# Another opening of the first batch in a gated cross- and self-attention layer: loads counted by use on two queues, four banks for the first row maxima, and transposes moved in the second loop

## The diff under test

The constants are loaded on two queues, SyncE's (x, context, Wk, bk, identity, bq, Wq) and ScalarE's (key rows, Wv, bv, bo, gate, Wo), and four semaphores count them by use, where one semaphore counted all eleven. TensorE begins with K, in two banks that the turned scores use later, then X, Q and V. The fill of the query slab is gone (all its rows that are read are written by later loads); the two fills of the key slab wait for the key rows alone, and on ScalarE the K split stands ahead of the fill. The 32 first row maxima go in turn through four banks, two of which belong to the turned scores. In self-attention, five tasks get another place: V from 0B to 0A, X1 from 1B to 1C, W0 from 1C to 2A, W1 from 2B to 2C, Y0 from 6B to 6C.

```diff
--- before.py
+++ after.py
@@ -128,6 +128,9 @@
     ps_s, ps_t, ps_o, ps_m = banks
 
     consts = sem("consts")
+    k_consts = sem("k_consts")
+    q_consts = sem("q_consts")
+    key_loaded = sem("key_loaded")
     gp_set = sem("gp_set")
     gate_ready = sem("gate_ready")
     gbo_ready = sem("gbo_ready")
@@ -202,6 +205,10 @@
             elif kind == "m" and not (last and i == 3):
                 yield kind, i, 4 * b + i + 1
 
+    def first_bank(i):
+
+        return (ps_s, ps_t)[i % 4 // 2][:, i % 2, :]
+
     PLACES = [(k, place) for k in range(16) for place in "AB"]
     ORDER = [t for place in PLACES for t in TASKS.get(place, [])]
 
@@ -242,20 +249,16 @@
             sp.dma_start(ctx_sb[:, :], ctxT[bass.ds(b, 1)].rearrange("o p t -> p (o t)")).then_inc(ctx_loaded, 16)
 
         load_x(0, True)
-        for dst, src in ((ident, identity), (wk_sb, wk), (wv_sb, wv)):
-            sp.dma_start(dst[:, :], src).then_inc(consts, 16)
-        sp.dma_start(key_init[:, :, :], key_rows).then_inc(consts, 16)
-        for dst, src in ((wq_sb, wq), (wo_sb, wo)):
-            sp.dma_start(dst[:, :, :], src.rearrange("(h p) n -> p h n", p=P)).then_inc(consts, 16)
-        for dst, src in ((bq_sb, bq), (bk_sb, bk)):
-            sp.dma_start(dst[:, :], src).then_inc(consts, 16)
-        for dst, src in ((bv_sb, bv), (bo_sb, bo), (gate, g_xattn)):
-            sp.dma_start(dst[:, :], src.partition_broadcast(P)).then_inc(consts, 16)
+        for dst, src in ((wk_sb, wk), (bk_sb, bk)):
+            sp.dma_start(dst[:, :], src).then_inc(k_consts, 16)
+        for dst, src in ((ident, identity), (bq_sb, bq)):
+            sp.dma_start(dst[:, :], src).then_inc(q_consts, 16)
+        sp.dma_start(wq_sb[:, :, :], wq.rearrange("(h p) n -> p h n", p=P)).then_inc(q_consts, 16)
         side["gate load"](sp)
 
         def load_pack(b, p, first=False):
             if first and p == 0:
-                sp.wait_ge(slabs_set, 3)
+                sp.wait_ge(slabs_set, 2)
             if p == 0:
                 for split in (k_hi_ready, k_lo_ready):
                     sp.wait_ge(split, 2 * b + 2)
@@ -379,9 +382,11 @@
         add_bias(B - 1)
 
     def scalar(act):
-        act.wait_ge(consts, 16 * 11)
-        act.activation(gate[:, :], gate[:, :], ACT.Tanh).then_inc(gate_ready, 1)
-        side["gate"](act)
+        act.dma_start(key_init[:, :, :], key_rows).then_inc(key_loaded, 16)
+        act.dma_start(wv_sb[:, :], wv).then_inc(consts, 16)
+        for dst, src in ((bv_sb, bv), (bo_sb, bo), (gate, g_xattn)):
+            act.dma_start(dst[:, :], src.partition_broadcast(P)).then_inc(consts, 16)
+        act.dma_start(wo_sb[:, :, :], wo.rearrange("(h p) n -> p h n", p=P)).then_inc(consts, 16)
 
         def task(kind, i, b, first=False, ps=None):
             ps = bank(kind, i) if ps is None else ps
@@ -434,12 +439,19 @@
                     side["scalar"](act, k)
 
 
+        act.wait_ge(k_consts, 16 * 2)
+        for i in range(2):
+            task("K", i, 0, True, ps=ps_t[:, i, :])
+        act.wait_ge(key_loaded, 16)
         act.copy(k_slab[:, 1::2, :], key_init[:, 1:2, :].broadcast_to([P, HEADS // 2, T])).then_inc(slabs_set, 1)
         for i in range(2):
             task("X", i, 0)
+        act.wait_ge(q_consts, 16 * 3)
         for i in range(2):
-            task("K", i, 0, True)
             task("Q", i, 0, True)
+        act.wait_ge(consts, 16 * 5)
+        act.activation(gate[:, :], gate[:, :], ACT.Tanh).then_inc(gate_ready, 1)
+        side["gate"](act)
         task("m", 3, 0, True)
         body(0, first=True)
         with act.Fori(1, B - 1) as b:
@@ -513,7 +525,8 @@
             dve.wait_ge(s_ready, 16 * n + i + 1)
             if i == 0 and not first:
                 dve.wait_ge(m_turned, n - 1)
-            dve.tensor_reduce(row_max[:, par, t, c:c + 1], ps_s[:, i % S_BANKS, :], AX.X, ALU.max).then_inc(max_done, 1)
+            ps = first_bank(i) if first else ps_s[:, i % S_BANKS, :]
+            dve.tensor_reduce(row_max[:, par, t, c:c + 1], ps, AX.X, ALU.max).then_inc(max_done, 1)
 
         def body(b, first=False, last=False):
             for k in range(16):
@@ -535,18 +548,21 @@
                     side["vector"](dve, k)
 
         statistics(0, True)
+        dve.wait_ge(key_loaded, 16)
+        dve.tensor_copy(k_slab[:, 0::2, :], key_init[:, 0:1, :].broadcast_to([P, HEADS // 2, T])).then_inc(slabs_set, 1)
         normalize(0, True)
 
-        dve.wait_ge(consts, 16 * 11)
-        dve.tensor_copy(q_slab[:, :, :], key_init[:, 0:1, :].broadcast_to([P, SLABS, T])).then_inc(slabs_set, 1)
-        dve.tensor_copy(k_slab[:, 0::2, :], key_init[:, 0:1, :].broadcast_to([P, HEADS // 2, T])).then_inc(slabs_set, 1)
+        dve.wait_ge(k_consts, 16 * 2)
+        for i in range(2):
+            task("K", i, 0, ps=ps_t[:, i, :])
+        dve.wait_ge(q_consts, 16 * 3)
+        for i in range(2):
+            task("Q", i, 0)
+        dve.wait_ge(consts, 16 * 5)
+        for i in range(2):
+            task("V", i, 0, True)
         dve.wait_ge(gate_ready, 1)
         dve.tensor_scalar(gated_bo[:, :], bo_sb[:, :], gate[:, 0:1], None, ALU.mult).then_inc(gbo_ready, 1)
-        for i in range(2):
-            task("K", i, 0)
-            task("Q", i, 0)
-        for i in range(2):
-            task("V", i, 0, True)
         for n in range(2):
             for c in range(HP):
                 for t in range(QT):
@@ -560,8 +576,6 @@
         tail["vector"] = task
 
     def tensor(pe):
-        pe.wait_ge(consts, 16 * 11)
-
         def task(kind, i, b, prev, ps=None):
             if prev is not None:
                 for s, v in freed(*prev):
@@ -625,11 +639,15 @@
             i = 4 * c + t
             if i == 0:
                 pe.wait_ge(pack_loaded[p], PACK_LOAD * (b + 1))
-            if not (first and i < S_BANKS):
+            ps = first_bank(i) if first else ps_s[:, i % S_BANKS, :]
+            if first:
+                if n > 0 or i >= 4:
+                    pe.wait_ge(max_done, 16 * n + i - 4 + 1)
+            else:
 
                 last = i - S_BANKS if i >= S_BANKS else i + (16 - i - 1) // S_BANKS * S_BANKS - 16
                 pe.wait_ge(max_done, 16 * n + last + 1)
-            pe.matmul(ps_s[:, i % S_BANKS, :], q_slab[0:96, 2 * p + c // 2, t * P:(t + 1) * P],
+            pe.matmul(ps, q_slab[0:96, 2 * p + c // 2, t * P:(t + 1) * P],
                       k_slab[0:96, HP * p + c, :], start=True, stop=True).then_inc(s_ready, 1)
 
         def exp_scores(b, p, c, h, first=False):
@@ -640,6 +658,9 @@
                 pe.wait_ge(m_loaded[p % 2], MAX_LOAD * (2 * b + p // 2 + 1))
             if not (first and i < T_BANKS):
                 pe.wait_ge(exp_done, 64 * b + i - T_BANKS + 1)
+            else:
+
+                pe.wait_ge(max_done, 32 - T_BANKS + i + 1)
             pe.matmul(ps_t[:, i % T_BANKS, :], k_slab[0:100, HP * p + h, c * P:(c + 1) * P],
                       q_slab[0:100, 2 * p + h // 2, :], start=True, stop=True).then_inc(st_ready, 1)
 
@@ -678,12 +699,20 @@
                 if last:
                     side["tensor"](pe, k, had)
 
-        for kind, i in (("X", 0), ("X", 1), ("K", 0), ("Q", 0), ("K", 1), ("Q", 1), ("V", 0), ("V", 1)):
-            in_turn(kind, i, 0)
+        pe.wait_ge(k_consts, 16 * 2)
+        for i in range(2):
+            task("K", i, 0, None, ps=ps_t[:, i, :])
+        pe.wait_ge(q_consts, 16 * 3)
+        for kind in "XQ":
+            for i in range(2):
+                in_turn(kind, i, 0)
+        pe.wait_ge(consts, 16 * 5)
+        for i in range(2):
+            in_turn("V", i, 0)
         for n in range(2):
             for c in range(HP):
                 for t in range(QT):
-                    max_scores(n, n, c, t, 0, n == 0)
+                    max_scores(n, n, c, t, 0, True)
             if n == 0:
                 in_turn("m", 3, 0)
         body(0, first=True)
@@ -824,8 +853,8 @@
             eng.wait_ge(s, v)
 
 
-    TASKS = {(0, "B"): ["V"], (0, "C"): ["X0"], (1, "B"): ["X1"], (1, "C"): ["W0"], (2, "B"): ["W1"],
-             (3, "C"): ["Q0"], (4, "A"): ["N"], (4, "C"): ["K"], (5, "C"): ["Q1"], (6, "B"): ["Y0"],
+    TASKS = {(0, "A"): ["V"], (0, "C"): ["X0"], (1, "C"): ["X1"], (2, "A"): ["W0"], (2, "C"): ["W1"],
+             (3, "C"): ["Q0"], (4, "A"): ["N"], (4, "C"): ["K"], (5, "C"): ["Q1"], (6, "C"): ["Y0"],
              (7, "A"): ["Y1"], (7, "C"): ["L"]}
     AHEAD = {"X": 1, "K": 1, "Q": 1, "V": 0, "W": -1, "Y": -1, "L": -1, "N": -2}
     PLACES = [(u, place) for u in range(UNITS) for place in "ABC"]
```

## What the kernel has to compute

```python
x = x + tanh(g_xattn[0]) * cross_attention(layernorm(x), ctx, ctx, Wq, bq, Wk, bk, Wv, bv, Wo, bo)   # 16 heads of 16
x = x + tanh(g_ffn[0])  * ffn(layernorm(x), ...)

def ffn(X):
    nx = rmsnorm(X, g1)
    X = X + attention(nx)             # 4 heads of 64, one K and one V shared by all heads
    nx = rmsnorm(X, g2)
    return X + shared(nx) + top_2_of_8_experts(nx)
```

## Baseline

| | |
|---|---|
| median of 3 runs | 1272.92 us |
| profiled execution, its own time | 1273.47 us |
| its span in the trace | 1271.6 us |
| TensorE matmul, busy share of the span | 90% |
| VectorE | 72% |
| ScalarE | 54% |
| chain that ended last: TensorE, VectorE, DMA | 71%, 12%, 5% |
| TensorE busy, 0 to 30 us | 10.80 us, granted clock 1.00 |
| TensorE busy, 30 to 57 us | 21.94 us, granted clock 0.50 |
| VectorE busy, 30 to 57 us | 21.14 us |
| TensorE busy, 760 to 800 us (self-attention) | 39.33 us, granted clock 1.00 |

### Profiler output for the unedited kernel

One profiled execution on the slowest core, in us unless ns is written; L12 is line 12 of the kernel. 1 busy time (PEld: TensorE's weight loads), 2 busy tenths in 40 slices (PEclk: granted clock), 3 DMA queues, 4 the chain that ended last, 5 costly groups with the idle time before them and its releaser, 6 DMA issues.

```text
span 1271.6 us, 23924 instructions
## 1 busy us (share of the span) xinstructions
PE 1145.9 (90%) x6640; PEld 728.6 (57%) x6641; DVE 911.2 (72%) x2077; ACT 686.2 (54%) x1531; POOL 328.1 (26%) x544
## 2 busy tenths in 40 slices
PE   3899999999999999989889999999989989999970
PEld 1344554545454544534356666666668778888860
DVE  4777868786767777765366798888885756666656
ACT  2166656565666666555645666666654524444430
POOL 1000101010100101004333357564443304444440
PEclk9599999999999999998999999999998999999995
DMA  4413323332323322332102443444448433333329
GB/s 111 90 27 76 66 55 83 67 92 55 73 58 89 67 63 71 67 89 70 54 18 108 142 158 108 157 165 159 156 157 293 154 82 101 98 102 95 103 83 380
DMA packets 68822, 134.82 MB, mean 106 GB/s; under 512 B 13216, under 2 KB 37152, under 8 KB 68768
## 3 DMA queue, kind: packets, MB, share of 16 engines
q1 hardware_dynamic: 61088, 112.05, 31.3%
q0 software_dynamic: 6528, 17.90, 3.9%
q10 hardware_dynamic: 1152, 4.19, 0.8%
HBM read 61.16 MB, written 40.98 MB: 80 GB/s over the span
## 4 chain that ended last, share of the span: by engine, by line
PE 71%; DVE 12%; DMA 5%; ACT 4%; issue 4%; SPq 3%; DVEq 0%; POOL 0%; ACTq 0%; POOLq 0%
PE at_ps_s L632 11%; PE at_ps_o L655 9%; PE at_ps_s L1990 8%; PE at_ps_t L643 6%; DVE xa_row_max L516 6%; PE at_ps_o L1248 3%; PE at_ps_t L1234 3%; PE at_ps_m L1978 3%; PE at_ps_m L1265 2%; PE at_ps_m L1198 2%; PE at_ps_m L612 2%; PE at_ps_m L1210 2%; PE at_ps_m L579 2%; PE at_ps_s L1265 2%; PE at_ps_m L1929 2%
## 5 line engine op out<-in xcount | busy, mean ns | idle before, releaser
L516 DVE TENSOR_REDUCE xa_row_max<-at_ps_s 128x1 f32<-128x512 f32 x512 | 329.7, 685 | 146.0 <-PE at_ps_s L632 144.9
L412 ACT ACTIVATE xa_probs<-at_ps_t 128x512 f32<-128x512 f32 x512 | 285.2, 597 | 187.9 <-PE at_ps_t L643 186.7
L632 PE MATMUL at_ps_s<-xa_k_slab,xa_q_slab 96*128 96x512 f32 x512 | 248.6, 492 | 20.8 <-DMA xa_q_slab<-xa_q_lo 9.3
L643 PE MATMUL at_ps_t<-xa_q_slab,xa_k_slab 100*128 100x512 f32 x512 | 210.9, 416 | 0.4 <-ACT xa_probs L412 0.4
L632 PEld LDWEIGHTS at_ps_s<-xa_k_slab,xa_q_slab 96*128 96x128 f32 x512 | 100.3, 196 | 185.5 <-DVE xa_row_max L516 151.6
L655 PE MATMUL at_ps_o<-xa_probs,xa_v_aug 128*32 128x512 f32 x1024 | 137.3, 608 | 1.1 <-ACT xa_probs L412 0.9
L333 POOL TENSOR_TENSOR xa_tick<-xa_tick 128x1 f32<-128x1 f32 x40 | 7.7, 192 | 451.3 <-PE at_ps_o L655 372.6
L643 PEld LDWEIGHTS at_ps_t<-xa_q_slab,xa_k_slab 100*128 100x128 f32 x512 | 97.7, 192 | 24.1 <-ACT xa_probs L412 11.8
L1762 ACT ACTIVATE mo_s_act<-at_ps_s 128x256 f32<-128x256 f32 x72 | 27.7, 385 | 102.5 <-PE at_ps_s L1990 102.5
L1234 PEld LDWEIGHTS at_ps_t<-xa_ident,sa_probs 128*128 128x128 f32 x512 | 58.8, 144 | 33.2 <-issue 22.9
L1501 POOL DMA_INDIRECT rows_x_scratch<-ro_x_rows,mo_slots x64 | 71.6, 1118 | 19.4 <-issue 19.4
(11 more groups left out here) (226 smaller groups left out, 2391.4 us busy)
## 6 DMA issues: line engine op xcount, KB each, us to landing
mo_x_tiles<-rows_x_scratch SPq DMA_DIRECT2D x72, 129.0 KB, 2.1
xa_k_slab<-xa_k_hi SPq DMA_DIRECT2D x128, 64.0 KB, 2.4
xa_q_slab<-xa_q_hi SPq DMA_DIRECT2D x64, 128.0 KB, 2.4
ro_x_rows<-sa_xn SPq DMA_DIRECT2D x16, 512.0 KB, 4.1
mo_y_in<-rows_y_scratch SPq DMA_DIRECT2D x16, 512.0 KB, 8.6
mo_stage<-in_w13T SPq DMA_DIRECT2D x9, 512.0 KB, 3.6
xa_xt<-in_x SPq DMA_DIRECT2D x8, 512.0 KB, 3.4
xa_k_slab<-xa_k_lo SPq DMA_DIRECT2D x64, 64.0 KB, 2.3
```

The lines of the kernel that those rows point to most:

```text
L412: act.activation(probs[:, i % 8, :], ps_t[:, i % T_BANKS, :], ACT.Exp, scale=DK ** -0.5).then_inc(exp_done, 1)
L516: dve.tensor_reduce(row_max[:, par, t, c:c + 1], ps_s[:, i % S_BANKS, :], AX.X, ALU.max).then_inc(max_done, 1)
L632: pe.matmul(ps_s[:, i % S_BANKS, :], q_slab[0:96, 2 * p + c // 2, t * P:(t + 1) * P], k_slab[0:96, HP * p + c, :], start=True, stop=True). ...
L643: pe.matmul(ps_t[:, i % T_BANKS, :], k_slab[0:100, HP * p + h, c * P:(c + 1) * P], q_slab[0:100, 2 * p + h // 2, :], start=True, stop=True ...
```

## A guess before measuring

The prediction took a serial chain to bound the opening, then VectorE's row maxima, then a TensorE with almost no idle in self-attention. Its sum was 1272.9 - 8.7 - 4.4 - 3 = 1256.8 us, range 1251 to 1262.5.

## On the chip

Run time went down by 0.67%.

The changed kernel takes 1263.51 us, the median of 4 runs (1262.66 to 1268.27), against 1273.03 us for the kernel before, the median of 4 runs (1272.62 to 1275.52). The ratio is 0.9933, with a 95% interval of 0.9915 to 0.9951: faster by 0.5 to 0.85%. The forecast was 1256.8 us with a range of 1251 to 1262.5, so the direction was right and more than a third of the expected gain did not come.

What follows compares the result with a forecast made beforehand.

Steps and rivals of the forecast that it cites:

- The four banks: First row maxima: four banks let VectorE reduce back to back, saving 0.29 us on most of 16 pairs, 4.4 us in all.
- the moved tasks of the self-attention loop: Self-attention: moving Y behind the scores hides most of TensorE's wait, about 0.5 us per batch in seven batches, 3 us.
- The early start: Before the steady loop: keys and fills start when their own loads land; first score near 20.7 us instead of 29.37, 8.7 saved.
- The loads: Opening: keys and fills no longer wait for the slowest of eleven constants, which landed at 12.23 us.
- The K split: Opening: K would be split by about 9 us.
- The fill: Opening, ScalarE: its key fill would be over by about 12.4 us and x copied by 13.5.
- Q: Opening: with x copied by 13.5 us, Q would be split by about 17.
- From the Q split to the first score: End of the opening: from Q split at about 17 us to the first score near 20.7, key parts hidden behind Q.
- stays at its lower level there or rises: First row maxima: TensorE's clock stays at its lower level or rises; VectorE is the limit either way.
- The later slab loads: After the opening: later slab packs and the row-maximum load shift too, landing about 2 us before the loop wants them.
- The way to slower: Self-attention: later residual add delays TensorE's transposes 2 to 3 us in seven batches, costing 18, ending near 1278; slower 0.03.

## Review

### Why the prediction was wrong

The main cause of the measured outcome: two parts carry it in about equal shares. The four banks alone, put into the kernel before, took 0.9968 of its time (4.1 us), and the moved tasks of the self-attention loop alone 0.9965 (4.5 us). The early start, which the prediction made the largest term, took 1.0002 of the time alone (0.9988 to 1.0015): nothing. The three multiply to 0.9935, and the whole change measured 0.9933.

**The early start, forecast at 8.7 us, is the step that failed.** The prediction followed one chain, from the loads over the K split, ScalarE's fill of the key slab, its copies of the turned x and the Q split to the first score, and put that score at 20.7 us. It came at 30.30 in the trace of the changed kernel (29.37 before), 9.6 us late. The links, forecast against trace:

- The loads. K was forecast split by 9 us, which needs its constants near 6 (an estimate: some 2 us of matmuls at the full clock and 0.7 for the last split). TensorE got them at 9.22. The x load and the key rows, 512 KB each, now leave together at 0.72 on two queues, and landing times grew: 5.1 us for x (3.3 before), 7.1 for the bias of K (4.1). That the one queue slowed the other is the likely reading; no run tests it alone. Besides, the new semaphore makes TensorE wait for the weights and the bias of K together. The weights, issued at 1.64, landed 5.9 us later, at 7.5, and the matmuls of K read no bias, so by an estimate from these rows 1.7 us of the delay could have been spared.
- The K split. Its four matmul records took 3.78 us at half speed, as the first work after an idle start; at the 0.46 us that a record took later it would be 1.84. ScalarE loaded its function table only at 11.38, for 1.28 us, but that cost little: K's second half left TensorE at 13.00 and its high part takes 0.69 us, so 13.94, when ScalarE had split both, could at best have been 13.7.
- The fill. It began at 13.83 and ended at 17.4, not 12.4, and the copies of x, which stand behind it, at 18.4, not 13.5. Up to here 4.9 us were lost.
- Q. The prediction gave 3.5 us from the x copies to the end of the split; the trace shows 8.15, from 18.41 to 26.56. That was too little even at the full clock: two matmul tasks, an activation and the low part are 1.96 + 1.88 + 0.69 + 0.75 = 5.3 us by the kernel before, which is 1.8 us of the lateness. The other 2.8 are the clock: it fell inside the 4.05 us for which TensorE was idle ahead of Q, and the matmuls took 6.50 us where 3.67 were enough at the full clock.
- From the Q split to the first score, 3.7 us forecast and 3.74 in the trace: this link was right.

With ScalarE copying x ahead of the fill, TensorE idled 0.77 us ahead of Q, Q ran at the full clock in 3.67 us and the first score came at 26.85. So the order on ScalarE and the clock together cost 3.45 us of what was forecast; the rest went into loads, K and a chain that was summed too short. The prediction did say that the clock "stays at its lower level there or rises"; it said so of the maxima, where VectorE is the limit, and did not ask it of Q, where TensorE is.

On the clock, the Trainium skill's page "TensorE: Matmul & The Clock Gate", section "What's actually happening", says that the throttled state is the default and that activity releases it. The rows agree: 0.50 in the stretch of Q after the idle 4.05 us, and 0.98 in the next.

**The four banks, forecast at 4.4 us, were right.** Put into the kernel before alone they measured 4.1 us (2.6 to 5.6), and the pairs of maxima went from one in 1.58 us to one in 1.20 us. The later slab loads did not hold them up, as forecast.

**The moved tasks of the self-attention loop, forecast at 3 us, were about right in size and wrong in place, so the size was luck.** The forecast was half a microsecond in each of seven batches, since TensorE's wait of 0.47 us before the transposes of Y would be hidden. That wait did go, and the steady batch went from 40.28 to 40.24 us only: TensorE then waits 0.65 us for ScalarE's copy of V before the transposes of X, and 0.25 us between the halves of Y. ScalarE's order is the reason: it copied V at 793.30, though TensorE had finished V at 791.1, because a copy of the attention's output and an exponential stand ahead of it in its program. The gain lies at the two ends of the loop. In the traces of nine kernels, the stretch from the end of cross-attention to the first Y took 84.0 to 86.2 us with the old places and 82.3 to 83.8 with the new, 2.0 us less in the mean; some 1.4 of these are the wait for the copy of x ahead of the very first output projection (1.55 to 1.87 us, then 0.18 to 0.55). The last two batches give some 1.1 us more. Timed alone the moves gained 4.5 us (2.9 to 6.0), so about a third of their gain is not located. A fall of the clock in the second steady batch, in three of the five traces with the new places and in none of the four with the old, costs 1.7 us where it comes; that the moves cause it is not shown.

**The way to slower**, VectorE's residual add delaying TensorE's next transposes by 2 to 3 us a batch, did not appear: TensorE's waits over three steady batches list ScalarE alone.

### What to carry to other kernels

When a load is waited for alone instead of with ten others, follow the chain again from its real landing time under the new traffic, one engine at a time, with the program order of each: here TensorE started 3 us earlier, and K at half speed, one copy behind a 3.6 us fill and Q at the lower clock gave all of it back. Count in a new semaphore only what its waiter reads. Ask for TensorE's clock wherever TensorE is the limit and has just been idle: here a gap of 4.05 us was followed by matmuls that took 6.50 us instead of 3.67. In a loop where one engine is busy 98% of the time, a removed wait is worth something only if the engine that it waited for is not met again a few tasks later.

### What the runs showed of the hardware

The rows give the granted clock as 1.00 up to about 17 us, but TensorE's first matmuls run at half speed there: the four records of K take 3.78 us (0.95 each), the eight of Q 6.50 us (0.81 each) at a granted 0.50, and 3.67 us (0.46 each) at 1.00 with x copied ahead of the fill. With the moved tasks alone the recorded clock is 1.00 up to 31 us, yet the first four records of Q take 3.48 us and the other four 1.88. So a 1.00 ahead of the first recorded fall is not to be trusted, in the table of the kernel before either; durations are. The Trainium skill's page "TensorE: Matmul & The Clock Gate", section "Seeing it yourself", warns that clock events in traces have been seen to be unreliable.

A fall of the clock does not need idle time ahead of it. In the trace of the changed kernel it falls to 0.50 at 747.9 us, with TensorE busy 11.69 of the 11.9 us from 736 on; the work just before was sixteen matmuls of 8 columns each (1.92 us), and so it was in the two other traces with this fall. What else it hangs on is not shown: the other six traces run the same matmuls there and keep 1.00.

GpSimd's one-element addition took 2.07 us, from 7.83 to 9.90 us, while VectorE's fill ran from 7.59 to 9.85; in the kernel before, with VectorE idle, it took 0.19 us. It held the normalisation of x up by 1.9 us, which cost nothing here since K was on TensorE until 13.0. The Trainium skill's page "SBUF — State Buffer", section "SBUF: two separate sides", says that VectorE and GpSimd share one pair of ports, and that a VectorE instruction in a two-port mode or a GpSimd instruction, whichever starts first, holds it for the whole instruction while the other waits. The two rows agree, if the fill ran in such a mode, which no row says.
